# First attention of a four-layer kernel: float32r row-halved scores, two-bank jobs, one interleaved part per round

## The diff under test

The first layer gets a function of its own, `cross_attention`. Q and K are projected straight into head-major layout (weights on the stationary side, tokens as columns) and split in two float32r parts, hi and lo. Six DMAs for Q and six for K copy them to 48 rows at partition 0 and 48 rows at partition 64, so that two groups can be multiplied in the two halves of the array's rows. Two more rows in each half hold the maxima. A job takes two banks, and there are three slots. The order of a round is rewritten: scores, values, the next batch's maxima, norm and the two pieces of the query projection are merged in one part, and everything else follows in a row.

```diff
-WORK, O_BANK = 6, 6
+WORK, O_BANK, SLOTS = 6, 6, 3
...
+def cross_attention(nc, own, sb, sem, io, ps, x, ident, identb, gates, neg_half, kept, work):
...
+    HI, LO, TOP = slice(0, 2 * HD), slice(2 * HD, 3 * HD), 3 * HD
+    ALL = TOP + 2
+    PAIRS_G, UNITS, RING, LAG = GROUPS // 2, 16, 6, 2
...
+    def units(numbers):
+
+        out = []
+        for n in numbers:
+            out.append(("s", n, 0))
+            if n % 2 and n > LAG:
+                out.append(("pv", (n - LAG) // 2, 0))
+        return out
+
+    fill = steps("norm", [0, 1, 2], 2) + steps("xn", [0], 2) + steps("q", range(2), 2)
+    order = merge(units(range(UNITS)) + steps("pv", [UNITS // 2 - 1], 0), steps("p1", range(UNITS), 1), fill) \
+        + steps("mtr", [0], 1) + steps("qspread", [0], 2) + steps("kv", [0], 2) + steps("otr", range(BT), 0) \
+        + steps("otr2", [0], 0) + steps("fc", [0], 0) + steps("wsum", [0], 2) + steps("stats", [0], 0)
+    jobs = Jobs(SLOTS, ("xn", "q", "kv", "p1", "mtr", "s", "otr", "otr2", "fc"), order, BATCH, [0] * SLOTS)
...
+                if what == "qspread":
+                    sp.wait_ge(q_lo_done, 2 * b + 2)
+                    j = ("s", UNITS - 1)
+                    if not (isinstance(b, int) and b < 2):
+                        sp.wait_ge(full[jobs.slot(j)], jobs.before(b - 2, j) + 1)
+                    for rt in range(2):
+                        rows = slice(64 * rt, 64 * rt + 64)
+                        for at, part in ((0, q_hi), (HD, q_hi), (2 * HD, q_lo)):
+                            at += 64 * rt
+                            sp.dma_start(qT[par][at:at + HD, :, :, :].bitcast(F32), part[rows, :, :].bitcast(F32)).then_inc(q_spread, 16)
+                if what == "kv":
+                    sp.wait_ge(k_lo_done, b + 1)
...
+                            sp.dma_start(kT[par][at:at + HD, :, :].bitcast(F32), part[rows, :].bitcast(F32)).then_inc(k_spread, 16)
...
+                if what == "p1":   # VectorE
...
+                    nc.vector.tensor_reduce(neg_max[:, t, :, 2 * ip:2 * ip + 2, gi], banks(*j).rearrange("p r (i k) -> p r i k", i=2),
+                                            AX.X, ALU.max, negate=True).then_inc(done[jobs.slot(j)], 1)
...
+                if what == "s":    # ScalarE
...
+                    nc.scalar.activation(probs[:, n % RING, :, :], banks(*j), ACT.Exp).then_inc(done[jobs.slot(j)], 1)
...
+                if what == "q":    # TensorE
...
+                    for e in range(2):
+                        for k in range(KT):
+                            op = nc.tensor.matmul(banks("q", n)[:, 0, e * SEQ:e * SEQ + SEQ], wq[:, k, 2 * n + e, :],
+                                                  xnT[:, k, :], start=(k == 0), stop=(k == KT - 1))
...
+                if what == "p1":
...
+                    for e in range(2):
+                        for rt in range(2):
+                            rows = slice(64 * rt, 64 * rt + TOP)
+                            op = nc.tensor.matmul(banks("p1", n)[:, rt, e * SEQ:e * SEQ + SEQ],
+                                                  qT[par][rows, 2 * ip + e, gi, t * P:t * P + P], kT[par][rows, gi, :],
+                                                  start=True, stop=True)
...
+                if what == "s":
...
+                    for rt in range(2):
+                        rows = slice(64 * rt, 64 * rt + ALL)
+                        op = nc.tensor.matmul(banks("s", n)[:, rt, :], kT[par][rows, 2 * half + go, kb * P:kb * P + P],
+                                              qT[par][rows, 2 * ip:2 * ip + 2, 2 * half + go, :], start=True, stop=True)
...
-        layer(attention, work=work, windowed=False)
+        layer(cross_attention, work=work)
```

More of the change, by code:

```diff
@@ L1747, in out_heads, with q_pairs, k_pairs @@
         return w.reshape(HALVES, ROWS, REP, HD, -1).swapaxes(1, 2).reshape(w.shape)
+    def q_pairs(w):
+        return rows(w.reshape(-1, GROUPS // 2, 2, REP, HD).transpose(0, 1, 2, 4, 3).reshape(w.shape)).reshape(P, KT, GROUPS // 2, P)
+    def k_pairs(w):
+        return rows(w.reshape(-1, GROUPS // 2, 2, HD).transpose(0, 2, 3, 1).reshape(w.shape))
     def parts(a):
@@ L1772, in layouts @@
         "ident": np.eye(P, dtype=np.float32),
-        "c_wq": rows(L0_xattn_Wq.T),
-        "c_wkv": rows(np.concatenate([L0_xattn_Wk.T, L0_xattn_Wv.T], 1)),
+        "c_wq": q_pairs(L0_xattn_Wq.T),
+        "c_wk": k_pairs(L0_xattn_Wk.T),
+        "c_wv": rows(L0_xattn_Wv.T),
         "c_wo": rows(out_heads(np.ascontiguousarray(L0_xattn_Wfc.T))),
```

322 lines of the change are left out of this document (added).

## The computation

```python
def _L0_xattn_ref(q, k, v, Wq, Wk, Wv, Wfc, bfc):   # 32 heads, 8 groups, head dim 16
    qh = (q @ Wq.T).reshape(N, S_, HEADS, HEAD_DIM).transpose(0, 2, 1, 3)
    kh = (k @ Wk.T).reshape(N, S_, GROUPS, HEAD_DIM).transpose(0, 2, 1, 3)
    vh = (v @ Wv.T).reshape(N, S_, GROUPS, HEAD_DIM).transpose(0, 2, 1, 3)
    kh = jnp.repeat(kh, GROUP_HEADS, axis=1)
    vh = jnp.repeat(vh, GROUP_HEADS, axis=1)
    score = jnp.einsum('bhqd,bhkd->bhqk', qh, kh) / math.sqrt(HEAD_DIM)
    attn = jax.nn.softmax(score, axis=-1)
    out = jnp.einsum('bhqk,bhkd->bhqd', attn, vh)
    out = out.transpose(0, 2, 1, 3).reshape(N, S_, EMBED)
    return out @ Wfc.T + bfc
x = x + jnp.tanh(g_xattn[0]) * _L0_xattn_ref(_layernorm(x, axis=-1), ctx_2048, ctx_2048, ...)
```

## The kernel as it stood

| | before |
|---|---|
| time, median of 3 | 1914.3 us |
| profiled execution: its own time | 1915.91 us |
| its span | 1914.1 us |
| PE (TensorE) busy over the span | 1539.5 us (80%) |
| DVE (VectorE) busy | 1068.3 us (56%) |
| ACT (ScalarE) busy | 841.4 us (44%) |
| POOL (GpSimd) busy | 424.3 us (22%) |
| window 200 to 250 us: PE, DVE, ACT, POOL busy | 43.94, 32.87, 26.79, 9.41 us |
| mean granted clock of TensorE | 0.916 |

### Its profile

How to read it: one execution, slowest core, us unless ns; L and a number is a source line. 1 busy time by engine, 2 the same in 40 slices (tenths; PEclk the granted TensorE clock), 3 DMA queues, 4 the chain that set the end, 5 groups by cost and what they waited for, 6 DMA issues and landing times. The chain is left out here.

```text
span 1914.1 us, 27600 instructions
## 1 busy us (share of the span) xinstructions
PE 1539.5 (80%) x10060; PEld 901.4 (47%) x10060; DVE 1068.3 (56%) x1899; ACT 841.4 (44%) x1180; POOL 424.3 (22%) x376
## 2 busy tenths in 40 slices
PE   5888988898727999994889999999999973555444
PEld 3445544453626888883443544535545431222222
DVE  5666776664353344443544555445554525878873
ACT  3555555554203333331333435334343344667763
POOL 1111111120022232210220211202111011555543
PEclk9899999999757999998989999999999987778877
DMA  5111000000413564433210100001000031000000
GB/s 215 35 35 35 11 34 23 34 1 2 158 50 112 179 214 145 164 113 111 83 30 6 36 12 25 13 23 37 12 24 2 2 112 48 11 11 11 12 21 22
DMA packets 38289, 106.48 MB, mean 56 GB/s; under 512 B 4400, under 2 KB 14640, under 8 KB 34224
## 3 DMA queue, kind: packets, MB, share of 16 engines
q1 hardware_dynamic: 29696, 85.41, 12.4%
q0 software_dynamic: 5760, 18.88, 3.2%
q10 hardware_dynamic: 2736, 0.86, 0.2%
HBM read 81.28 MB, written 23.07 MB: 55 GB/s over the span
## 5 line engine op out<-in xcount | busy, mean ns | idle before, releaser
L508 DVE TENSOR_REDUCE w_neg_max<-ps 128x2 f32<-128x512 f32 x256 | 173.2, 689 | 113.8 <-PE ps L700 112.0
L608 ACT ACTIVATE w_probs<-ps 128x512 f32<-128x512 f32 (+1 forms) x256 | 131.8, 544 | 152.3 <-PE ps L720 152.3
L508 DVE TENSOR_REDUCE c_neg_max<-ps 128x2 f32<-128x512 f32 x256 | 165.1, 683 | 15.1 <-PE ps L689 14.3
L608 ACT ACTIVATE c_probs<-ps 128x512 f32<-128x512 f32 x256 | 131.0, 619 | 46.2 <-PE ps L717 45.9
L689 PE MATMUL ps<-c_kT,c_qT 96*128 96x256 bf16 x512 | 98.9, 285 | 20.8 <-DVE c_neg_max L508 13.7
L696 PE MATMUL ps<-w_kT,w_qT 99*64 99x256 bf16 x1024 | 106.2, 288 | 6.6 <-DVE w_neg_max L508 4.2
L1644 PE MATMUL ps<-f_w,f_xqT 128*128 128x512 bf16 x256 | 83.8, 500 | 32.3 <-DVE f_h L1519 23.3
L700 PE MATMUL ps<-w_mask_q,identb 128*128 128x512 bf16 x256 | 101.5, 396 | 0.0
L717 PE MATMUL ps<-w_qT,w_kT 102*128 102x512 bf16 (+1 forms) x256 | 90.8, 357 | 9.2 <-DVE w_neg_max L508 5.2
L717 PE MATMUL ps<-c_qT,c_kT 99*128 99x512 bf16 x256 | 85.2, 388 | 10.3 <-DVE c_neg_max L508 8.2
L720 PE MATMUL ps<-w_mask_k,identb 128*128 128x512 bf16 (+1 forms) x256 | 90.1, 354 | 0.0
(11 more groups left out here) (298 smaller groups left out, 3588.6 us busy)
## 6 DMA issues: line engine op xcount, KB each, us to landing
m_wgu<-in_m_wgu SPq DMA_DIRECT2D x8, 1408.0 KB, 6.2
y_d<-m_y SPq DMA_DIRECT2D x8, 1280.0 KB, 6.2
c_w_raw<-in_f_w SPq DMA_DIRECT2D x8, 1024.0 KB, 4.8
m_w_raw<-in_f_w SPq DMA_DIRECT2D x8, 1024.0 KB, 7.4
m_wd<-in_m_wd SPq DMA_DIRECT2D x8, 768.0 KB, 7.0
c_ctxT<-in_ctxT SPq DMA_DIRECT2D x8, 512.0 KB, 3.5
m_rows_d<-m_xn SPq DMA_DIRECT2D x8, 512.0 KB, 5.6
w_d<-m_w_int SPq DMA_DIRECT2D x8, 512.0 KB, 3.7
```

The source lines that it names most:

```text
L508: nc.vector.tensor_reduce(neg_max[:, t, h:h + 2], bank(*j).rearrange("p (h k) -> p h k", h=2), AX.X, ALU.max, negate=True).then_inc(done[j ...
L608: nc.scalar.activation(weights(n), src, ACT.Exp).then_inc(done[jobs.slot(j)], 1)
```

## Forecast, written ahead of the run

TensorE's queue with its short waits was taken to bound a round: 33 us interleaved plus 19.6 of tail make 52.6, 3.6 below 56.2. Six rounds give 22 us, start and last two rounds about 10: 1882 us, range 1842 to 1920.

## On the chip

New time over old: 1.0283, so slower.

The kernel after takes 1969.39 us (median; 1968.77 to 1971.22) against 1915.79 us for the kernel before beside it: a ratio of 1.0283, 95% interval 1.0265 to 1.0302. It is slower by 53.6 us, where 1882 us had been forecast.

What follows compares the result with a forecast made beforehand.

Steps and rivals of the forecast that it cites:

- the tail: End of a round with nothing beside it, from last exponential and value product to output: 19.6 us.
- the start: Ahead of the first full rounds: shorter than before, saving about 10 us together with the last two rounds.
- The interleaved part of a round: Scores, values, next maxima and query projection merged: TensorE 29.7 us, VectorE about 24, taken as 33 us.
- an allowance of 3.3 us for slots and drains: In the merged part, 33 us taken over TensorE's 29.7, for only three two-bank slots and drains behind q pieces.
- ahead of need: Two-part Q and K data, spread over partitions by DMA, would arrive before use; no time was added for it.
- The work of each engine: First attention: splitting of Q and K goes, with 64 Q transposes (about 4 us of TensorE per batch) and 16 for K.
- the float32r pairs: Maxima and scores as 64 and 32 products in pairs of row halves: estimated 8 us and 5.6 us.
- The other side that was named: First attention: weight loads keep pairs from overlapping and three slots stall; round 58 us, kernel 1930 us; chance of slower 0.17.

## Afterwards

### Why the prediction was wrong

- **The cause of the measured time.** The change made the kernel slower by 53.6 us because TensorE, which bounded the layer before, now waits: for reductions that hold one of only three two-bank slots, at half clock behind those waits and the waits of the tail (the part of a round in which nothing is merged beside maxima transpose, K, V and output), and at the start for the spread of Q and K, their copies over partitions by DMA. With products put into the idle stretches that have no other use, the granted clock in the loop rose from about 0.86 to 0.98, the round fell from 61.5 to 57.6 us and the kernel took 23.4 us less. With scores and maxima in alternating order as well it took another 20.9 us less: 1925.1 us, 1.0052 of the kernel before. With four of the six query spreads left out, at the price of less exact scores, it took another 18.9 us less: 1906.2 us, 0.9945.
- **The interleaved part of a round (scores, values, next maxima, norm and query projection merged) was summed to 33 us and took 40.8.** This step failed. The sum added TensorE's work (29.7 us) and an allowance of 3.3 us for slots and drains. The work was about right; the waits are three times the allowance. At full clock, with extra products filling idle stretches, the part still took 38 us, of which TensorE's own work is about 28 (an estimate: 32.0 us busy, less some 3.7 for sixteen extra products). With reductions of half the columns (0.69 us instead of 1.22) and the rest unchanged, it took 33.5. A maxima job holds its slot for the product and its drain (0.54 us) and the reduction (1.22), 1.77 us at the least and 2.1 in the median, and TensorE, which takes its jobs in order, stops where the next job finds its slot held. In the order of this kernel two maxima jobs often follow each other in one slot: in the stretches where only these jobs run TensorE waits 0.85 us for that in every 3.25 at full clock, and with the shorter reduction the same stretch takes 2.72. Before the change a maxima job held its one-bank slot for 1.5 us in the median; by these figures six slots of 512 columns could pass some 1.4 times as many columns in a us as three of 1024, an estimate. The Trainium skill, TensorEngine Tiling (Array Packing), section PSUM Bottleneck, says that tiling speeds TensorE up but not the emptying of PSUM; the trace agrees, with 0.34 us from one group of four maxima products to the next and 1.22 us for their reduction.
- **The clock was not in the sum.** This step is missing. The kernel before held 1.00 through whole rounds in the loop, and the forecast carried every duration over at that clock. After the change TensorE is mostly idle for some 3 to 4 us twice a round and runs at 1.2 GHz behind that, in all for some 17 us of 61.5. With the idle stretches filled the round fell by 3.9 us in the mean, and by about 5 in the rounds that held full clock throughout, of which 3 lie in the interleaved part. The Trainium skill, TensorE: Matmul & The Clock Gate, section A second HAM failure mode: psum-queue depth-cycling, describes a changing clock for a kernel whose TensorE idles briefly between groups while it cycles through PSUM; that filling the idle stretches brought the clock back agrees with it.
- **The start was taken to be shorter and is 21 us longer.** This step had the wrong sign. The prediction took the copies by DMA to run ahead of need, and so at no cost. For the first two batches they do not: with four of six query spreads left out the first exponential came 17.5 us earlier and the kernel took 13.4 us less. The reductions hold up the start too: halved, they brought the first exponential 9.6 us earlier, and the alternating order alone brought it 9.4 earlier.
- **In the loop the spreads are not free either.** With the clock held, four of six left out shortened each round by 1.0 us, all of it in the tail, where ScalarE issues the DMAs of the maxima for 4.4 us before it empties K and V, and TensorE waits 1.0 us for that.
- **The tail was summed to 19.6 us and took 20.4**, of which half clock made up the excess: with the clock held it took 18.3 to 18.6, extra products included.
- **The work of each engine fell as forecast**, and the float32r pairs are faster than estimated: 0.34 us for four maxima products, 5.4 us per batch where 8 were taken. The products got shorter on an engine that then waits.
- **The other side that was named**, a round of 58 us through weight loads that keep the pairs apart and slots that stall, had its second half right and its first half wrong, and was too small. Six rounds longer by 1.8 us make 1925 us, not the 1930 given with it.

Not tried: four or more slots of another shape (all eight banks are in use), so that the number of slots is argued and only the time for which one is held was varied; one-bank jobs with the new products; DMAs of the maxima issued by another engine; and spreads begun earlier. Half the reduction also halves VectorE's work on the maxima; that VectorE was busy for 25.8 of 38 us and TensorE waited for it only at certain jobs speaks for the slots and their order and against VectorE's work as a whole, but no run parts the two. How the start of 28.6 us to the first loop round divides between clock, order, reductions and spreads is known only as far as the runs above tell it, and their effects need not add up. Why the interleaved part ran at a lower clock with fewer spreads alone, and why the clock in the MoE's first products is higher after the change (0.64 against 0.57 in the 107.6 us behind the last output), is open too.

### What to carry to other kernels

When jobs are made larger and slots fewer, do not add the engines' work alone. Take the time for which a slot is held (product, eviction, the way back) and follow the jobs in the order in which TensorE takes them: where does one meet a slot that is still held? An average is not enough. Here 35 jobs of about 1.9 us in three slots make 22 us, well under TensorE's 29.7, and the part still stalled, because jobs that belong to the same slot come close together. Then look for stretches in which TensorE idles for microseconds, since what follows them may run at half clock. Compare orders only at equal clock. Data that arrives "ahead of need" in a loop is on the path for the first batches, its transfer rate is worth reading from a row first, and an engine that issues DMAs while the DMA engines are busy can be held up by the issues.

### What the runs showed of the hardware

- Shorter waits gave no time back while the clock could fall. The alternating order alone moved the round by +0.8 us at a granted clock of 0.83 in the loop, against 0.86; with extra products in both kernels the same edit gave -1.5 us in the mean, and about -1 in rounds at full clock.
- DMA issues were slower while the DMA engines were full. Four issues in ScalarE's queue took 4.4 us in a tail with a DMA share of 1.08, and 3.4 us in one with 0.55. From issue to landing the rows of the maxima took 8.3 and 10.7 us in the median (high and low part, 100 to 440 us of the kernel after), and 4.1 and 3.4 with four of six query spreads left out.
- Float32r products in the two row halves, contraction 48, four of 256 columns: one group to the next 0.34 us at full clock, 0.085 us each, where two bf16 products of 256 columns of the kernel before took 0.22 us, 0.11 each. The MoE's float32r products, which use all rows, start 0.148 us apart for 320 columns, 0.118 for 256 by the same rate (an estimate); a pair in the two row halves takes 0.17, less than two of these and more than one, so it overlaps only in part.
- DMAs from 64 partitions to 16, SBUF to SBUF with 4 KB rows, ran at 118 to 127 GB/s with a DMA share of about 1, where the loads from HBM in the first 25 us ran at up to 414 GB/s. The Trainium skill, SBUF — State Buffer, section Door 1: The DMA port swizzle, ties a transfer's rate to the ports that its partitions reach; worked out from its table, 16 partitions reach 4 ports at 27.2 GB/s each, an estimate of 109 GB/s; the measured rate is near it and a little above. No run varied the partitions.
